# Attention values: one 128-column load for two heads in place of two 64-column loads

## The diff under test

In the value product the two products per sequence (64 columns of transposed probabilities each, 17 columns of values each) become one: all 128 columns of probabilities are loaded and the 34 columns of both heads' values are streamed. The result has four blocks of 64 partitions by 17 columns for each sequence, of which two (a head's probabilities with the other head's values) are never read. The product of a step takes 272 PSUM columns in place of 136, and ScalarE copies it out with two instructions on 64 partitions each in place of one on 128. The counts on `o_out` are doubled.

```diff
             def out_o(k):
...
-                act.activation(ou[k % 4].rearrange("p b e -> p (b e)"), ps[:, 6, 0:SB * VW],
-                               ACT.Copy).then_inc(sem("o_out"), 1)
+                for j in (0, 1):
+                    act.activation(ou[k % 4][64 * j:64 * j + 64],
+                                   ps[64 * j:64 * j + 64, 6, 0:2 * SB * VW].rearrange(
+                                       "p (b h e) -> p b h e", h=2, e=VW)[:, :, j, :],
+                                   ACT.Copy).then_inc(sem("o_out"), 1)
...
             def sums_inv(k):
-                dve.wait_ge(sem("o_out"), k + 1)
+                dve.wait_ge(sem("o_out"), 2 * k + 2)
...
                 if k:
-                    pe.wait_ge(sem("o_out"), k)
+                    pe.wait_ge(sem("o_out"), 2 * k)
                 for d in range(SB):
-                    for j in (0, 1):
-                        ins = mm(ps[64 * j:64 * j + 64, 6, VW * d:VW * (d + 1)],
-                                 pt[k % 2][:, P * d + 64 * j:P * d + 64 * j + 64], vals[:, b + d, 2 * hp + j, :],
-                                 start=True, stop=True)
+                    ins = mm(ps[:, 6, 2 * VW * d:2 * VW * (d + 1)], pt[k % 2][:, P * d:P * (d + 1)],
+                             vals[:, b + d, 2 * hp:2 * hp + 2, :].rearrange("p h e -> p (h e)"),
+                             start=True, stop=True)
                 ins.then_inc(sem("pv_done"), 1)
...
             pe.wait_ge(sem("pt"), 2 * STEPS)
-            pe.wait_ge(sem("o_out"), STEPS)
+            pe.wait_ge(sem("o_out"), 2 * STEPS)
```

## What the kernel has to compute

```python
q, k, v = (qkv[0], qkv[1], qkv[2])
scores = jnp.einsum('bhqd,bhkd->bhqk', q, k) * scale
attn = jax.nn.softmax(scores + causal, axis=-1)
out = jnp.einsum('bhqk,bhkd->bhqd', attn, v)
```

## Baseline

| | |
|---|---|
| time, median of 3 runs | 513.71 us (513.66 to 514.19) |
| time of the profiled execution | 513.56 us |
| span in its profile | 511.7 us |
| TensorE matmul busy | 319.0 us (62%) |
| TensorE weight load busy | 258.7 us (51%) |
| VectorE busy | 351.9 us (69%) |
| ScalarE busy | 223.7 us (44%) |
| GpSimd busy | 184.2 us (36%) |
| value product (L1343), matmul busy | 35.6 us, 1024 passes |
| window 210 to 240 us: TensorE matmul busy, granted clock | 28.28 of 30 us, 1.00 |
| window 210 to 240 us: ScalarE busy, VectorE busy | 20.22 and 18.96 of 30 us |

### One profiled run, no edit

The page is one execution under the profiler, slowest core; times in us unless marked ns, Lnnn a source line. Parts: engine busy times, 40 slices in busy tenths (PEclk is TensorE's granted clock), DMA queues, the critical chain, the costliest instruction groups (busy, mean ns, idle before and its releaser), DMA issues.

```text
span 511.7 us, 8044 instructions
## 1 busy us (share of the span) xinstructions
PE 319.0 (62%) x3087; PEld 258.7 (51%) x3087; DVE 351.9 (69%) x615; ACT 223.7 (44%) x338; POOL 184.2 (36%) x187
## 2 busy tenths in 40 slices
PE   0059891000574899999986249999898400008997
PEld 0047660000453788888874048887686300007886
DVE  0178899998689655656638964335899999993332
ACT  0144240134461467676765542333995319404330
POOL 1124409494286035554111020000489429940000
PEclk9999996555677899999999559999999955557999
DMA  5467021020017134454000000000000000000111
GB/s 127 127 194 287 23 72 57 22 95 0 0 25 150 31 75 104 114 111 105 3 3 1 0 0 1 0 0 0 0 1 1 0 0 0 0 0 21 53 51 51
DMA packets 15389, 24.39 MB, mean 48 GB/s; under 512 B 3820, under 2 KB 12044, under 8 KB 15324
## 3 DMA queue, kind: packets, MB, share of 16 engines
q1 hardware_dynamic: 15276, 22.85, 17.0%
q0 software_dynamic: 80, 1.08, 0.5%
HBM read 11.58 MB, written 4.46 MB: 31 GB/s over the span
## 4 chain that ended last, share of the span: by engine, by line
DVE 44%; PE 38%; issue 6%; ACT 5%; SPq 4%; DMA 3%; POOL 0%; ACTq 0%; DVEq 0%
PE ps L1470 13%; PE ps L1493 9%; PE ps L1343 4%; PE ps L1332 4%; DVE arena L1185 4%; DMA arena<-in_x 3%; DVE mxs L1186 3%; DVE arena L982 3%; SPq L251 2%; DVE st L882 2%; DVE arena L1010 2%; DVE negm L1004 2%; DVE rs L785 2%; DVE mxs L1150 2%; DVE mxs L897 2%
## 5 line engine op out<-in xcount | busy, mean ns | idle before, releaser
L1470 PE MATMUL ps<-arena 128*128 (+1 forms) x384 | 90.1, 394 | 5.7 <-ACT arena L728 5.6
L1470 PEld LDWEIGHTS ps<-arena 128*128 128x128 f32 x384 | 72.2, 190 | 23.1 <-ACT arena L728 8.3
L1219 PE MATMUL ps<-ident,sc 128*128 128x128 f32 x7 | 2.6, 397 | 115.9 <-DVE sc L929 49.9
L1219 PEld LDWEIGHTS ps<-ident,sc 128*128 128x128 f32 x7 | 1.1, 173 | 117.4 <-issue 75.9
L1114 DVE TENSOR_REDUCE mxs<-arena (+1 forms) x48 | 33.6, 716 | 27.6 <-ACT arena L728 27.4
L1493 PE MATMUL ps<-arena 128*128 128x256 f32 x204 | 46.7, 393 | 2.8 <-ACT arena L774 2.8
L728 ACT ACTIVATE arena<-ps 128x544 f32 (+1 forms) x48 | 29.3, 622 | 37.3 <-PE ps L1470 37.3
L1004 DVE TENSOR_REDUCE negm<-ps 128x8 f32<-128x544 f32 x32 | 23.2, 724 | 32.2 <-PE ps L1321 32.2
L1493 PEld LDWEIGHTS ps<-arena 128*128 128x128 f32 x204 | 40.4, 198 | 9.0 <-ACT arena L774 3.1
L645 ACT ACTIVATE arena<-arena,sc 128x544 f32<-128x544 f32 x32 | 23.9, 748 | 32.2 <-DVE arena L1010 32.2
L1332 PE MATMUL ps<-ident,arena 128*68 128x128 f32 x256 | 34.2, 278 | 4.0 <-ACT arena L652 4.0
(11 more groups left out here) (201 smaller groups left out, 762.5 us busy)
## 6 DMA issues: line engine op xcount, KB each, us to landing
arena<-arena SPq DMA_DIRECT2D x64, 136.0 KB, 2.9
arena<-in_x SPq DMA_DIRECT2D x6, 576.0 KB
out<-h SPq DMA_DIRECT2D x17, 128.0 KB, 1.7
token_scratch<-arena SPq DMA_DIRECT2D x4, 288.0 KB
token_scratch<-in_txt POOLq DMA_DIRECT2D x1, 1024.0 KB, 8.3
h<-token_scratch SPq DMA_DIRECT2D x2, 512.0 KB, 4.8
h<-token_scratch SPq DMA_DIRECT2D x1, 896.0 KB, 4.8
arena<-in_L_tok_W_mlp SPq DMA_DIRECT2D x3, 256.0 KB, 14.0
```

What stands on the lines that cost most here:

```text
L1470: ins = mm(ps[:, 2 * m + a, 0:GT], w[:, c, P * (2 * m + a):P * (2 * m + a + 1)], x2T[:, c, bass.ds(GT * n, GT)], start=c == 0, stop=c == D ...
```

## On the chip

Change in run time: +4.0%.

The changed kernel takes 534.79 us (median of 4 runs, 531.36 to 537.48), against 513.95 us for the kernel before (median of 4, beside it). The ratio is 1.040 (95% interval 1.034 to 1.046): slower by 20.8 us. The profiled execution took 537.48 us, with a span of 535.7 us.

A forecast was written before the change was run, and what follows sets the result against it. TensorE was taken to set the pace in the attention loop: 0.58 us more over some 28 of 32 steps, 16 us, plus perhaps 1 for the first four, ScalarE's copies free; predicted 530.5 us, range 522 to 537.

The forecast's parts named there:

- The price of a load: Float32 weight loads on TensorE: estimated about 85 ns fixed plus 0.8 ns a column, 53 ns of loading for 64 columns.
- the 105 and 107 ns: Value product: 105 ns of loading proper for 128 columns; 16 passes at about 107 ns make 1.7 us a step.
- The overlap of halves: Old value product: passes 29 ns apart, about half of 53, so loads for the two column halves overlap in pairs.
- The value product: Attention loop: 1.7 us against 0.93 us for 32 x 29 ns, adding about 0.75 us to TensorE in each step.
- The longer step: Attention loop, the step without the ScalarE wait: 2.64 us becomes 3.39 us.
- The wait for ScalarE: Attention loop: TensorE's 0.29 us wait for ScalarE's copies, in one of two steps, vanishes.
- the 0.58 of the forecast: Attention loop: a step grows from a mean of 2.81 to 3.39 us, 0.58 us.
- 1 for the first four together: Loop start: the first four steps, which share the engines with other work, may add 1 us.
- 0.58 for each of the 28 others: Attention loop: 0.58 us a step over some 28 of the 32 steps, 16 us.
- the second copy costs nothing: ScalarE, busy 20 of 30 us in the loop, has room for its second copy, which costs nothing.

## Looking back

### Why the prediction was right, and where its sizes were off

**The main cause.** The change lost an overlap of weight loads. In the old kernel a step's 32 loads of 64 columns alternated between the lower and upper half of the array's columns, went in pairs, and stood 28 ns apart on average (1.01 us, less the 0.14 of the last, over 31). In the new one 16 loads of 128 columns stand 112 ns apart (1.87 us, less 0.19, over 15). Per column that is twice the price: 0.44 ns and 0.87 ns. The proof is the old kernel with nothing changed but the order, all lower halves first: its loads stood 58 ns apart within a half, and it took 536.2 us against 513.9, as slow as the changed kernel's 534.8. With 128-column loads but half the values streamed the kernel stayed at 534.0 us. With 16 loads of 64 columns, all into one half, and all 34 columns streamed it took 515.6 us.

**The price of a load.** The forecast took it from four rows of weight loads (138 ns at 64 columns and 163 at 96 in float32 products, 113 at 68 and 140 at 128 in transposes) and set about 107 ns for 128 columns. It measured 112. The rows of the products give 0.78 ns a column, so 100 ns (102 at the rounded 0.8); the 105 and 107 ns stand above what was worked out from them. A nearer row was there in the trace of the kernel before, for a later stage's float32 products with 128 columns loaded, and it gives 52 ns for the 64 columns from 64 to 128, 0.81 ns each (durations: least, median, greatest):

```profile
L1470 PEld LDWEIGHTS ps<-arena x384: 186/190/192, 307.8 to 403.1; 128*128 128x128 f32 x192
```

The Trainium skill, "TensorE: Matmul & The Clock Gate", section "LDWEIGHTS (loading the stationary operand)", gives columns divided by 1.2 as a load's ns; by it a load would take an estimated 53 ns for 64 columns and 107 for 128. The float32 products here come near it (58 and 112 ns apart); the transposes' loads do not, as 60 columns more cost only 27 ns.

**The overlap of halves.** The forecast read it from one number, a distance of 29 ns where a load should take 53. Changing nothing but the order showed it, and in the old kernel the starts of the single loads are pairs 6 to 7 ns apart. The Trainium skill, "TensorEngine Tiling (Array Packing)", section "Key Properties", says that different tiles can load weights and multiply in parallel. This case agrees for loads to two column halves, with 28 ns a load when the halves alternate against 58 within one half.

**The value product and the step.** The value product was forecast to grow by 0.75 us and grew by 0.76 (1.11 to 1.87). The longer step was forecast to go from 2.64 to 3.39 us and went to 3.31, because of a term that was not in the sum. Before, the first 64-column load waited 0.20 us after the transposes' last load, as it did in all kernels with 64-column loads. The 128-column loads follow the transposes without that pause. In loads the step reads 0.86 us more for the product (1.01 to 1.87) and 0.20 less for the pause, 0.66 in all. The wait for ScalarE, 0.29 us in every second step, vanished as forecast. Against the mean of 2.81 us the step grew by 0.50 us, not by the 0.58 of the forecast.

**The loop as a whole was met by luck.** The forecast had 17 us for all 32 value products, 1 for the first four together and 0.58 for each of the 28 others. From the first to the last row maximum the loop grew by 17.1 us, but 3 of the products lie behind that stretch, and the shares were others. In the trace the first five of its 31 steps, with 3 products, grew by 3.8 us, where the forecast has about 0.8. The 26 later steps, with one product each, grew by 13.3 us (0.51 each), where it has about 14.8. In the first five the granted clock is one part: it was 0.57 between 184 and 188 us and 1.00 before the change, and the eight transposes that fell into that stretch took 1.92 us in place of about 1.04. The same place had 0.60 in the old kernel with all lower halves first and 0.57 with half the values streamed, and 1.00 in the two experiments whose value product stayed short. Why the clock fell there is open: ahead of it TensorE waited 0.81 us for VectorE, but it did so before the change too.

**The copies.** That the second copy costs nothing was half right. In the loop the longer product hides it: TensorE was busy for 30.00 of 30 us. With the old, short products and the same two copies the kernel took 516.9 us, 3.0 more than before; TensorE's wait for ScalarE grew from 0.29 to 0.43 us in every second step, and the loop by 1.4 us. So the copies were not free in themselves; in the loop they stopped mattering because something worse took over the path. Behind the loop they are in the way in the changed kernel too, as the next rows show.

**The steps that were mis-sized.** The forecast was 530.5 us and the median 534.8, within the range of 522 to 537 but 4.3 us above the forecast. Too low were the start of the loop, by 3.0 us, and its end, by 1.8 (3.5 us from the last row maximum to the first residual, where three products at 0.58 are 1.7). The rest of the program took 0.6 us more. The 26 steps between came out 1.5 us below the forecast and hid a part of this. At the end the last two products are no longer hidden, and each is followed by its copies, for which TensorE waits. The timeline of the changed kernel:

```profile
281.87 1.94 PE L1345 MATMUL ps<-arena 128*128 128x34 f32 x16
...
283.85 0.58 ACT L661 ACTIVATE arena<-ps 64x136 f32<-64x136 f32 x2 [1.02 <-PE ps L1345]
...
284.57 1.94 PE L1345 MATMUL ps<-arena 128*128 128x34 f32 x16 [0.76 <-ACT arena L661]
...
286.55 0.58 ACT L661 ACTIVATE arena<-ps 64x136 f32<-64x136 f32 x2 [2.13 <-PE ps L1345]
...
287.23 5.61 PE L1401 MATMUL ps<-ident,ffn_w 128*128 128x128 f32 x36 [0.72 <-issue]
```

The same place in the kernel before:

```profile
261.86 1.11 PE L1343 MATMUL ps<-arena 128*64 128x17 f32 x32
...
263.44 1.11 PE L1343 MATMUL ps<-arena 128*64 128x17 f32 x32 [0.47 <-ACT arena L660]
...
264.59 0.28 ACT L660 ACTIVATE arena<-ps 128x136 f32<-128x136 f32 x1 [1.29 <-PE ps L1343]
...
264.98 4.42 PE L1399 MATMUL ps<-ident,ffn_w 128*128 128x128 f32 x36 [0.42 <-issue]
```

Two products at +0.83 us, two pairs of copies at +0.30, and the 36 transposes at +1.19 account for the 3.5 us that this stretch grew by. The transposes are the same instructions; during them the granted clock was 0.76, before 1.00. The forecast had the products at the end in its sum like all others, at 0.58 us each; the copies and the slower transposes were not in it. What of the clock belongs to the change stays open: one profile of each kernel does not separate it from the spread of single executions.

### What to carry to other kernels

Where small float32 products follow each other, count the columns to be loaded, not the passes, and look at the distance between passes: if it is below what one load costs, as the 28 ns were here, loads to different halves of the array overlap, and the order that alternates the halves is worth as much as the sizes are. Merging two half-width loads into one full-width load saved no load time here (58 ns a half, 112 the whole) and gave that overlap away, even though the extra products streamed for free. A total that comes out right can still be made of shares that did not: compare the start, the middle and the end of a loop by themselves. And when an added instruction on another engine seems to cost nothing, test it without the rest of the change: here the second copy was hidden by the loss it came with, and alone it showed.

### What the runs showed of the hardware

- Order alone decides whether 64-column float32 loads go in pairs, 28 ns apart on average, or one by one, 58 ns apart. One swap of two loops cost 22 us of 514.
- Where a run of loads into one half was followed by a run into the other, the two overlapped around the change of half: seven distances of 25 to 33 ns between distances of 58.
- The 64-column loads of the value product began 0.20 us after the end of the transposes' loads in every kernel that had them; 128-column loads, and the 68-column transposes' own, had no such pause when nothing else held them up. The weight-load rows of the kernel before and after, for the same place:

```profile
246.65 0.80 PEld L1332 LDWEIGHTS ps<-ident,arena 128*68 128x68 f32 x8
247.65 1.01 PEld L1343 LDWEIGHTS ps<-arena 128*64 128x64 f32 x32 [0.20 <-issue]
```

```profile
247.98 0.80 PEld L1335 LDWEIGHTS ps<-ident,arena 128*68 128x68 f32 x8
248.77 1.87 PEld L1345 LDWEIGHTS ps<-arena 128*128 128x128 f32 x16
```

- The 36 float32 transposes behind the loop took 4.4 us in the profile of the kernel before and 5.6 to 6.6 us in those of the changed kernel and of all four experiments. The granted clock from the last row maximum to the first residual was 0.92 in the changed kernel, 0.84 with the copies alone and 0.85 with the order alone, against 1.00 before. It is not simply the busier loop: the kernel with half the load had 88.94 us of matmul in a loop of 94.7 us, as the kernel before had 88.84, and its transposes still took 5.9 us at 0.92. Whether this is more than the chance of single executions was not settled.
